# Causal attention in a fused decoder layer: one weighing matmul stream for all eight query tiles of a head pair, the softmax reciprocals applied to its result, and scores as plain fp32 products

## The chip, the cores and the metric

The kernel runs on one core of one Trainium2 chip. The metric is device time in microseconds (us) of the whole launch. The names of the engines are those of the profile: PE is TensorE (matmuls), PEld its weight loads, DVE is VectorE, ACT is ScalarE, POOL is GpSimd, SP the engine that only issues DMAs here.

## The reference, cut to what matters

One decoder layer: causal self-attention over 4 sequences of 1024 tokens, width 256, 16 heads of 64; cross-attention; a mixture of 8 experts. Only self-attention is touched.

```python
qkv = inputs @ W_qkv                                   # (4, 1024, 256) @ (256, 3072)
q, k, v = jnp.split(qkv, 3, axis=-1)                   # each to (b, l, H=16, D=64)
score = jnp.einsum('bihd,bjhd->bijh', q, k) / D ** 0.5
masked_score = score * mask + 1e+30 * (mask - 1.0)     # mask: lower triangle
wmat = jax.nn.softmax(masked_score, axis=2)
out = jnp.einsum('bijh,bjhd->bihd', wmat, v).reshape(b, l, H * D)
return out @ W_out
```

All of it is fp32.

## The kernel before

The whole layer is one program of four blocks in turn: `self_attention`, `token_groups` (output projection, cross-attention), `route`, `experts`. A block ends on all engines before the next begins.

`self_attention` works through NI = 32 head pairs n, eight for each of four sequences. The body for two pairs is a loop (`pairs`), with the first two and the last two pairs written out; `par` is n modulo 2 and picks between double buffers. Every engine has a list of instructions in a fixed order, written by hand, and semaphores between the engines. For one pair:

- **Projections** (`project`). q and k are 128 features (two heads of 64) by 1024 tokens, made in four pieces of 512 columns (K0, Q0, K1, Q1). Weights and inputs are split into a high and a low fp32r part, and a piece is six fp32r matmuls of 512 columns. v comes in V0 and V1, 16 plain fp32 matmuls of 128 columns in all.
- **Halves of q and k.** ACT copies each piece out of PSUM as its high fp32r part (`high`), DVE subtracts that from PSUM for the low part (`low`).
- **Scores** (`scores`), query tile t = 0 to 7 of 128 queries, against keys 0 to 128(t+1). The two heads lie on partitions 0 to 63 and 64 to 127, the halves of TensorE's rows, and write to the PSUM tiles S[0] and S[1]. A block of up to 512 keys (but never under 256) is three fp32r matmuls a head: low q by high k, high q by low k, high by high. Two bf16 matmuls a head add the causal mask.
- **Softmax.** DVE takes the row maximum (`row_max`), ACT the exponential into `prob` with the row sum (`expo`), DVE the reciprocal of the two sums (`inverse`), POOL multiplies the probabilities by it in place (`shares`), DVE transposes in blocks of 32 (`turn`).
- **Weighing** (`weigh`). Product of transposed probabilities with v, in tiles of 32 rows (keys) by 64 columns (one head): 8 such tiles fill the array. Each of c = 0 (query tiles 0 to 3) and c = 1 (query tiles 4 to 7) has its own run over the key tiles k, 32 matmuls a key tile. v lies four times in `vrep`, copied by 16 DMAs a pair.
- **Output.** ACT copies the result to `ob` (`put`), SP stores it to `OT` in DRAM.

For a query tile t above 3 the scores of one head fill S[h], so `scores(t)` waits until both exponentials of t-1 are done. For t below 4 tiles take turns in its two halves.

In an iteration for pair n, TensorE does K1 and Q1 of n, scores 2 and 3, weighing c = 1 of pair n-1 with scores 4 in its middle, scores 5, weighing c = 0 of n, scores 6, K0 and Q0 of n+1, scores 7, V0 and V1 of n+1, and scores 0 and 1 of n+1.

## Time and profile before

| what | value |
|---|---|
| median of three runs | 2257.88 us (2252.25 to 2261.18) |
| the profiled execution's own time | 2242.33 us |
| its span in the trace | 2240.7 us |
| self-attention in it | from 0 to about 1418 us |
| TensorE busy over the span | 80%, mean granted clock 0.907 |

A row gives busy time of an engine, and idle time before a group of instructions with what ended it. "issue" is idle time in which the engine waited for nothing that the profile shows. Matmuls of a group overlap, so "mean" is the length of one and not the pace at which they start. A plain fp32 product stands in the records as two matmuls, an fp32r, a bf16 product and a transpose as one.

### The profile page before, as it was taken

To read this page: it belongs to the slowest core of one execution; us is meant where nothing else is said; L and a number is where in the kernel's file an instruction comes from. 1 tells how busy PE (TensorE), PEld (TensorE's weight loads), DVE (VectorE), ACT (ScalarE), POOL (GpSimd) and SP (SyncE) were. 2 spreads that over 40 slices of the span, in tenths; PEclk is the share of its full clock that TensorE was granted. 3 is DMA by queue.
4 is the path that set the end of the run, shared out by engine and by line. 5 is a ranking of instruction groups with operands and counts; after the bars stand their busy time and mean duration, and the time that the engine had idled before them with its cause. 6 is when DMAs were issued, how large, how long until landed. Compare 5 with 4: busy or idle time off the path is not lost. (4 is left out here: it accounts for less than half of the span.)

```text
span 2240.7 us, 77446 instructions
## 1 busy us (share of the span) xinstructions
PE 1786.9 (80%) x33034; PEld 1406.7 (63%) x33035; DVE 1247.8 (56%) x2375; ACT 745.9 (33%) x1615; POOL 1259.7 (56%) x1098
## 2 busy tenths in 40 slices
PE   6778777877777787777777876799989960999997
PEld 5666666666666666666666665577766640577775
DVE  4656565665565566565656656377655650355554
ACT  3333433433333343343334333033433330122221
POOL 4676677676668666767766766234443426133332
PEclk8889898999998899998988988799999985999999
DMA  7322332242233223223322323111112016501110
GB/s 224 94 65 66 76 101 62 62 101 62 61 91 87 62 61 92 71 62 92 85 67 63 96 54 101 53 48 48 48 51 90 1 65 249 186 29 30 33 33 16
DMA packets 98828, 170.13 MB, mean 76 GB/s; under 512 B 13736, under 2 KB 58103, under 8 KB 98264
## 3 DMA queue, kind: packets, MB, share of 16 engines
q1 hardware_dynamic: 92952, 146.36, 23.8%
q0 software_dynamic: 5280, 13.80, 1.9%
q8 instruction: 268, 4.39, 0.8%
q10 hardware_dynamic: 288, 5.24, 0.5%
q14 instruction: 40, 0.33, 0.0%
HBM read 67.68 MB, written 31.49 MB: 44 GB/s over the span
## 5 line engine op out<-in xcount | busy, mean ns | idle before, releaser
L239 POOL TENSOR_SCALAR prob<-prob,inv 128x640 f32<-128x640 f32 (+7 forms) x512 | 876.0, 1724 | 430.9 <-DVE inv L476 430.9
L411 ACT ACTIVATE prob<-S,nmax 128x640 f32<-128x640 f32 (+7 forms) x512 | 374.8, 738 | 579.8 <-DVE nmax L471 579.8
L471 DVE TENSOR_REDUCE nmax<-S 128x1 f32<-128x640 f32 (+7 forms) x512 | 359.7, 743 | 326.8 <-PE S L317 326.5
L330 PE MATMUL O<-x2r,vrep 32*64 32x128 f32 x16384 | 298.0, 291 | 204.2 <-issue 103.7
L330 PEld LDWEIGHTS O<-x2r,vrep 32*64 32x64 f32 x16384 | 270.9, 149 | 228.5 <-issue 120.2
L483 DVE STREAM_TRANSPOSE x2r<-prob 128x640 f32<-128x640 f32 (+3 forms) x256 | 259.0, 1031 | 125.0 <-POOL prob L239 125.0
L483 DVE STREAM_TRANSPOSE turned<-prob 128x128 f32<-128x128 f32 (+3 forms) x256 | 126.3, 505 | 121.2 <-POOL prob L239 120.9
L330 PE MATMUL O<-turned,vrep 32*64 32x128 f32 (+2 forms) x8192 | 138.7, 277 | 62.9 <-issue 62.3
L312 PE MATMUL S<-kh,ql 64*128 64x512 f32 (+2 forms) x768 | 171.3, 442 | 17.3 <-ACT prob L411 15.8
L330 PEld LDWEIGHTS O<-turned,vrep 32*64 32x64 f32 x8192 | 127.4, 150 | 75.6 <-issue 74.2
L293 PE MATMUL O<-ot,wh 128*128 128x512 f32 x512 | 167.1, 409 | 0.0
L1445 PE MATMUL HP<-w,x2r 128*128 x312 | 150.0, 605 | 0.5 <-DVE x2r L1512 0.5
L312 PE MATMUL S<-kh,qh 64*128 64x512 f32 (+2 forms) x768 | 146.8, 378 | 0.0
L312 PE MATMUL S<-kl,qh 64*128 64x512 f32 (+2 forms) x768 | 145.4, 374 | 0.0
L1483 PE MATMUL YP<-w,x2r 128*128 x624 | 142.0, 381 | 1.3 <-DVE x2r L1527 0.9
L1483 PEld LDWEIGHTS YP<-w,x2r 128*128 128x128 f32 x624 | 119.1, 191 | 34.8 <-issue 20.7
L293 PE MATMUL O<-ot,wl 128*128 128x512 f32 x256 | 113.8, 445 | 32.2 <-issue 31.8
L287 PE MATMUL O<-wraw,xf 128*128 128x128 f32 x1024 | 124.9, 281 | 7.0 <-DMA xf<-in_xT 7.0
L287 PEld LDWEIGHTS O<-wraw,xf 128*128 128x128 f32 x1024 | 118.8, 195 | 9.8 <-issue 6.6
L745 POOL TENSOR_TENSOR sc<-sc,rc 128x1232 f32<-128x1232 f32 x32 | 71.6, 2248 | 91.4 <-DVE rc L1063 91.4
L418 ACT ACTIVATE ob<-O 128x512 f32<-128x512 f32 x64 | 38.2, 597 | 254.0 <-PE O L330 254.0
L312 PEld LDWEIGHTS S<-kh,ql 64*128 64x128 f32 x768 | 79.1, 202 | 62.6 <-ACT prob L411 30.0
(156 smaller groups left out, 2601.1 us busy)
## 6 DMA issues: line engine op xcount, KB each, us to landing
vrep<-v SPq DMA_DIRECT2D x512, 128.0 KB
attention_t<-ob SPq DMA_DIRECT2D x64, 256.0 KB, 2.3
ot<-attention_t SPq DMA_DIRECT2D x8, 2048.0 KB, 8.2
w<-in_ffn_W SPq DMA_DIRECT2D x16, 1024.0 KB, 9.7
wraw<-in_attn_W_qkv SPq DMA_DIRECT2D x64, 192.0 KB, 3.6
sorted_rows<-zero SPq DMA_DIRECT2D x1, 5148.0 KB, 18.8
x2r<-sorted_rows POOLq DMA_DIRECT2D x39, 132.0 KB, 2.4
xf<-in_xT SPq DMA_DIRECT2D x8, 512.0 KB, 5.2
```

Of the source, the lines that this page charges most:

```text
L239: pool.tensor_scalar(at, at, inv[:, t, h:h + 1], None, ALU.mult).then_inc(pn_ready, 1)
L287: mm = pe.matmul(bank[:, a * P:(a + 1) * P], xf[:, kt, t * P:(t + 1) * P], wraw[:, par, kt, 2, :], start=(kt == 0), stop=(kt == KT - 1))
L293: mm = pe.matmul(bank[:, :], w[:, par, kt, qk, :], x[:, kt, c * 512:(c + 1) * 512], start=(m == 0), stop=(m == len(terms) - 1))
L312: pe.matmul(S[h][:, at], q[rows, par, t * P:(t + 1) * P], k[rows, par, keys], start=(i == 0), stop=(i == 2))
L330: mm = pe.matmul(O[h * D:(h + 1) * D, a, first * 32:P], vrep[rows, par, q, k, h * D:(h + 1) * D], turned[c][rows, h, k, q, first:, :].rear ...
L411: act.activation(prob[:, h, PROB_AT[t]:PROB_AT[t] + (t + 1) * P], S[h][:, base:base + (t + 1) * P], ACT.Exp, bias=nmax[:, t, h:h + 1], acc ...
L418: act.activation(ob[:, c].rearrange("p (t a j) -> p t a j", a=4, j=32), O[:, :, 0:P].rearrange("p a (t j) -> p t a j", j=32), ACT.Copy).th ...
L471: dve.tensor_reduce(nmax[:, t, h:h + 1], S[h][:, base:base + (t + 1) * P], AX.X, ALU.max, negate=True).then_inc(max_ready, 1)
L483: dve.transpose(turned[t // 4][:, h, 0:t + 1, :, t % 4, :], prob[:, h, PROB_AT[t]:PROB_AT[t] + (t + 1) * P] .rearrange("p (k b j) -> p k b ...
L745: pool.tensor_tensor(pv, pv, rc[:, a].unsqueeze(2).to_broadcast([P, H, SC]), ALU.mult).then_inc(p_ready, 1)
L1445: mm = pe.matmul(HP[q % 2][:, c * 512:(c + 1) * 512], xsT[:, q % 2, i, :], w1[:, e, i, c * 512:(c + 1) * 512], start=(i == 0), stop=(i == ...
L1483: mm = pe.matmul(YP[:, 0:DM], hT[:, j, :], w2[:, e, j, :], start=(j == 0), stop=(j == FF // P - 1))
```

## The change

Five things change in `self_attention`, and one small one in what loads the first inputs of the next block.

1. q and k are kept as plain fp32, one copy each, by ACT (`keep`). `low` is gone from DVE. A score block is one plain fp32 matmul a head, and its width is no longer at least 256.
2. The transposed probabilities of all eight query tiles are kept for both heads, in `x2r` and a new tile `turned`, and `weigh` has one run over the key tiles, in which a matmul covers all query tiles from k on: 256, 224, 192, 160, 128, 96, 64, 32 columns for k = 0 to 7. It is 256 matmuls a pair and not 384. The order of the query tiles is mirrored in every second pair.
3. Probabilities are not multiplied. Once a pair, `inverse` takes all 16 reciprocals, POOL spreads them to 128 x 1024 in `ob` (`reciprocals`), TensorE turns these in eight transposes (`spread`), ACT copies them to `rb` (the input tile `xin` of the next block, `spread_copy`), and POOL multiplies the weighed result by them (`shares`).
4. The whole weighing of pair n-1 is done in the iteration of n, in parts before scores 4, 5 and 6. A transposition of a tile above 3 is two instructions, and the first of tile 4 waits for the end of the weighing before.
5. Projections come in the order V0, Q0 | K0, V1 around scores 7. `OT` is stored once a pair, in one DMA or (mirrored) in eight.

```diff
-        qh = sb("qh", [P, 2, L], F32R)
...
+        qs = sb("qs", [P, L])
+        ks = sb("ks", [P, L])
...
+        both = [x2r[:, :, :].rearrange("p t n -> p (t n)")[:, 0:8192], sb("turned", [P, 8192])]
...
+        rb = g_in["xin"][:, :, :].rearrange("p t n -> p (t n)")
...
+            def store(n, par):
+                sp.wait_ge(ob_ready, n + 1)
+                if par == 0:
+                    sp.dma_start(OT[n], ob[:, :, :].rearrange("p t i -> p (t i)")).then_inc(o_out[0], 16)
+                else:
+                    for t in range(LT):
+                        sp.dma_start(OT[n, :, t * P:(t + 1) * P], ob[:, LT - 1 - t]).then_inc(o_out[1], 16)
...
-            load_group(sp, d, OT, g_in["ot"], g_in["xin"], in_ready, 0, 0)
-            store(NI - 1, 1, 2 * NI)
+            load_ot(sp, OT, g_in["ot"], in_ready, 0, 0)
+            store(NI - 1, 1)
+            load_x_in(sp, d, g_in["xin"], in_ready, 0, 0)
...
-            def shares(n, t):
-                for h in range(2):
...
-                    at = prob[:, h, PROB_AT[t]:PROB_AT[t] + (t + 1) * P]
-                    pool.tensor_scalar(at, at, inv[:, t, h:h + 1], None, ALU.mult).then_inc(pn_ready, 1)
+            def reciprocals(n, par):
+                pool.wait_ge(inv_ready, n + 1)
+                wait(pool, o_out[1 - par], 8 * n + 8 if par == 1 else 64 * n)
...
+                pool.tensor_copy(ob[:, :, :].rearrange("p t (h d) -> p (t h) d", h=2),
+                                 inv[:, :, :].rearrange("p t h -> p (t h)").unsqueeze(2)
+                                 .to_broadcast([P, 2 * LT, D])).then_inc(rec_ready, 1)
+            def shares(n):
+                pool.wait_ge(put_ready, 2 * n + 2)
...
+                pool.tensor_tensor(at, at, rb, ALU.mult).then_inc(ob_ready, 1)
...
-                    n_cols = max(min(width - 512 * c, 512), 256)
+                    n_cols = min(width - 512 * c, 512)
...
-                    for i, (q, k) in enumerate(((ql, kh), (qh, kl), (qh, kh))):
-                        for h in range(2):
-                            rows = slice(h * D, h * D + D)
-                            pe.matmul(S[h][:, at], q[rows, par, t * P:(t + 1) * P], k[rows, par, keys],
-                                      start=(i == 0), stop=(i == 2))
+                    for h in range(2):
+                        rows = slice(h * D, h * D + D)
+                        pe.matmul(S[h][:, at], qs[rows, t * P:(t + 1) * P], ks[rows, keys], start=True, stop=True)
...
+            def spread(n, par, last=False):
+                pe.wait_ge(rec_ready, n + 1)
...
+                for at in range(LT):
+                    t = at if par == 0 else LT - 1 - at
+                    mm = pe.transpose(O[:, 2 + at // 4, (at % 4) * P:(at % 4 + 1) * P],
+                                      ob[:, t], ident[:, :])
...
+                                x, first, n_at = (near, 0, 8) if k < 4 else (far, 4, 4)
+                                if par == 0:
+                                    at, cols = slice(k - first, n_at), slice(k * 32, 256)
+                                else:
+                                    at, cols = slice(4 - first, 12 - k - first), slice(0, (8 - k) * 32)
+                                mm = pe.matmul(O[h * D:(h + 1) * D, a, cols],
                                                vrep[rows, par, q, k, h * D:(h + 1) * D],
-                                               turned[c][rows, h, k, q, first:, :].rearrange("p t j -> p (t j)"),
+                                               x[h][rows, at, k % 4, q, :],
...
                 project(n, par, K1)
+                if not first:
+                    spread(n - 1, 1 - par)
                 project(n, par, Q1)
...
+                before(0)
+                scores(n, 4)
+                before(1, 2)
+                scores(n, 5)
+                before(3, 4, 5, 6, 7)
+                scores(n, 6)
...
+            def spread_copy(n):
+                for c in range(2):
+                    act.wait_ge(r_ready, 2 * n + c + 1)
...
+                    act.activation(rb[:, c * 512:(c + 1) * 512], O[:, 2 + c], ACT.Copy).then_inc(rb_ready, 1)
...
-            def low(k, par, u):
...
+            def turn(n, par, t, h):
+                dve.wait_ge(p_ready, 16 * n + 2 * t + h + 1)
+                if t == 4 and h == 0:
+                    wait(dve, o_ready, n)
```

In the rows below, "O<-x2r,vrep" is the tile written and the tiles read, "64x128" the shape of the output, and "x127" a number of like instructions, each product counted once.

**POOL, one pair in steady state.** Before, the multiplications of query tiles 0 to 4, with the splitting of the next pair's weights between them (tiles 5 to 7 follow):

```order
L239 TENSOR_SCALAR prob<-prob,inv 128x128 [waits inv_ready]
L239 TENSOR_SCALAR prob<-prob,inv 128x128
L239 TENSOR_SCALAR prob<-prob,inv 128x256 [waits inv_ready]
L239 TENSOR_SCALAR prob<-prob,inv 128x256
L216 CAST wh<-wraw 128x2x128 [waits w_in0]
L218 TENSOR_TENSOR wl<-wraw,wh 128x2x128 [waits high_split]
L239 TENSOR_SCALAR prob<-prob,inv 128x384 [waits inv_ready]
L239 TENSOR_SCALAR prob<-prob,inv 128x384
L216 CAST wh<-wraw 128x2x128
L218 TENSOR_TENSOR wl<-wraw,wh 128x2x128 [waits high_split]
L239 TENSOR_SCALAR prob<-prob,inv 128x512 [waits inv_ready]
L239 TENSOR_SCALAR prob<-prob,inv 128x512
```

After, the whole of a pair:

```order
L251 COPY ob<-inv 128x1024 [waits inv_ready,o_out1]
L229 CAST wh<-wraw 128x2x128 [waits w_in0]
L231 TENSOR_TENSOR wl<-wraw,wh 128x2x128 [waits high_split]
L229 CAST wh<-wraw 128x2x128
L231 TENSOR_TENSOR wl<-wraw,wh 128x2x128 [waits high_split]
L259 TENSOR_TENSOR ob<-ob,xin 128x1024 [waits put_ready]
```

Sixteen instructions on the probabilities are gone; one that spreads the reciprocals (L251) stands at the front, and one on the result (L259) at the end.

**TensorE, from the scores of query tile 2 to the weighing.** Before (L312 scores, L317 mask, L330 the weighing of c = 1 of the pair before):

```order
L312 MATMUL S<-kh,ql 128x384 [waits p_ready]
L312 MATMUL S<-kh,ql 128x384
L312 MATMUL S<-kl,qh 128x384 x2
L312 MATMUL S<-kh,qh 128x384 x2
L317 MATMUL S<-maskq,identq 128x128 x4
L312 MATMUL S<-kh,ql 128x512 [waits p_ready]
L312 MATMUL S<-kh,ql 128x512
L312 MATMUL S<-kl,qh 128x512 x2
L312 MATMUL S<-kh,qh 128x512 x2
L317 MATMUL S<-maskq,identq 128x128 x4
L330 MATMUL O<-x2r,vrep 64x128 [waits lo_ready,v_ready,x_ready]
L330 MATMUL O<-x2r,vrep 64x128 x127
```

After (L350 are the eight transposes of `spread`, L331 scores, L335 mask, L367 the weighing), with Q1 (L313) between the transposes and the scores:

```order
L350 MATMUL O<-ident,ob 128x128 x7
L313 MATMUL O<-ot,wl 128x512
L313 MATMUL O<-ot,wh 128x512 x2
L313 MATMUL O<-ot,wl 128x512
L313 MATMUL O<-ot,wh 128x512 x2
L331 MATMUL S<-ks,qs 128x384 [waits p_ready]
L331 MATMUL S<-ks,qs 128x384
L335 MATMUL S<-maskq,identq 128x128 x4
L331 MATMUL S<-ks,qs 128x512 [waits p_ready]
L331 MATMUL S<-ks,qs 128x512
L335 MATMUL S<-maskq,identq 128x128 x4
L367 MATMUL O<-x2r,vrep 64x256 [waits qk_ready,rb_ready,v_in,x_ready]
```

The row L330 stands for 128 matmuls of 128 columns; after, 32 of 256 columns stand before scores 4, and the two heads take turns between `x2r` and `turned`. The weighing waits on ACT's copies of the reciprocals, and no more on DVE's low half.

**DVE, from the maxima of tile 4 to those of tile 7.** Before:

```order
L471 TENSOR_REDUCE nmax<-S 128x1 [waits s_ready] x2
L483 STREAM_TRANSPOSE turned<-prob 128x16x32 [waits pn_ready] x2
L476 RECIPROCAL inv<-sums 128x2 [waits p_ready]
L471 TENSOR_REDUCE nmax<-S 128x1 [waits s_ready] x2
L483 STREAM_TRANSPOSE x2r<-prob 128x20x32 [waits o_ready,pn_ready]
L483 STREAM_TRANSPOSE x2r<-prob 128x20x32 [waits pn_ready]
L476 RECIPROCAL inv<-sums 128x2 [waits p_ready]
L471 TENSOR_REDUCE nmax<-S 128x1 [waits s_ready] x2
L483 STREAM_TRANSPOSE x2r<-prob 128x24x32 [waits pn_ready] x2
L463 SCALAR_TENSOR_TENSOR kl<-O,kh 128x512 [waits hi_ready]
```

After:

```order
L510 TENSOR_REDUCE nmax<-S 128x1 [waits s_ready] x2
L525 STREAM_TRANSPOSE x2r<-prob 128x512 [waits o_ready,p_ready]
L527 STREAM_TRANSPOSE x2r<-prob 128x128
L525 STREAM_TRANSPOSE turned<-prob 128x512 [waits p_ready]
L527 STREAM_TRANSPOSE turned<-prob 128x128
L510 TENSOR_REDUCE nmax<-S 128x1 [waits s_ready] x2
L525 STREAM_TRANSPOSE x2r<-prob 128x512 [waits p_ready]
L527 STREAM_TRANSPOSE x2r<-prob 128x256
L525 STREAM_TRANSPOSE turned<-prob 128x512 [waits p_ready]
L527 STREAM_TRANSPOSE turned<-prob 128x256
L510 TENSOR_REDUCE nmax<-S 128x1 [waits s_ready] x2
```

The reciprocals and the two low halves (L463) are gone, each transposition above tile 3 is two rows (L525, L527), and its wait is for the exponential itself, and once for the end of the weighing.

## Rows read from the trace of the kernel before

**Rows 1.** The page, parts 1 and 3: engines, and the queue that fetches instructions.
```profile
span 2240.7 us, 77446 instructions
...
PE 1786.9 (80%) x33034; PEld 1406.7 (63%) x33035; DVE 1247.8 (56%) x2375; ACT 745.9 (33%) x1615; POOL 1259.7 (56%) x1098
...
q8 instruction: 268, 4.39, 0.8%
```

**Rows 2.** The line that copies `v`, L404: count, durations, first and last start.
```profile
L404 ACT ACTIVATE v<-O x64: 586/595/603, 10.8 to 1354.7; 128x512 f32<-128x512 f32 x64
```

**Rows 3.** Busy time in stretches: busy us and (count) of PE, PEld, DVE, ACT, POOL; PE clock.
```profile
400.00:800.00 400.00, 309.36 (x8395) 257.57 (x8393) 233.23 (x404) 153.22 (x369) 275.49 (x187) 0.89 0.29 74
...
1420.00:1700.00 280.00, 261.61 (x1348) 193.53 (x1348) 174.52 (x409) 91.01 (x159) 111.36 (x164) 0.97 0.17 57
```

**Rows 4.** The page, part 5: line, engine, names, forms, count | busy, mean | idle, releaser.
```profile
L239 POOL TENSOR_SCALAR prob<-prob,inv 128x640 f32<-128x640 f32 (+7 forms) x512 | 876.0, 1724 | 430.9 <-DVE inv L476 430.9
...
L330 PE MATMUL O<-x2r,vrep 32*64 32x128 f32 x16384 | 298.0, 291 | 204.2 <-issue 103.7
...
L330 PE MATMUL O<-turned,vrep 32*64 32x128 f32 (+2 forms) x8192 | 138.7, 277 | 62.9 <-issue 62.3
...
L312 PE MATMUL S<-kh,ql 64*128 64x512 f32 (+2 forms) x768 | 171.3, 442 | 17.3 <-ACT prob L411 15.8
```

**Rows 5.** The same groups by shape, 50 to 1390 us: what ended TensorE's idle time.
```profile
L330 PE MATMUL O<-x2r,vrep 32*64 32x128 f32 x9920 | 210.7, 321 | 113.7 <-DVE ql L463 88.2 <-issue 25.1
...
L293 PE MATMUL O<-ot,wl 128*128 128x512 f32 x246 | 109.3, 444 | 32.2 <-issue 31.8
```

**Rows 6.** Timeline of TensorE in one head pair: start, length, instructions [idle before].
```profile
704.56 3.84 PE L287 MATMUL O<-wraw,xf 128*128 128x128 f32 x32
...
718.14 2.89 PE L330 MATMUL O<-x2r,vrep 32*64 32x128 f32 x182 [1.35 <-DVE ql L463]
...
722.60 1.37 PE L330 MATMUL O<-x2r,vrep 32*64 32x128 f32 x74 [1.57 <-issue]
...
727.37 1.89 PE L330 MATMUL O<-x2r,vrep 32*64 32x128 f32 x128 [1.18 <-issue]
...
731.39 1.52 PE L330 MATMUL O<-x2r,vrep 32*64 32x64 f32 x90 [2.14 <-issue]
...
735.16 2.15 PE L330 MATMUL O<-turned,vrep 32*64 32x128 f32 x148
...
739.10 1.36 PE L330 MATMUL O<-turned,vrep 32*64 32x64 f32 x108 [1.80 <-issue]
...
740.73 0.39 PE L312 MATMUL S<-kl,qh 64*128 64x512 f32 x2
...
740.96 0.40 PE L312 MATMUL S<-kh,qh 64*128 64x512 f32 x2
```

**Rows 7.** Groups by shape over the whole span: prices for what is added.
```profile
L471 DVE TENSOR_REDUCE nmax<-S 128x1 f32<-128x1024 f32 x62 | 73.0, 1219 | 21.0 <-PE S L317 21.0
...
L411 ACT ACTIVATE prob<-S,nmax 128x1024 f32<-128x1024 f32 x62 | 69.0, 1114 | 68.2 <-DVE nmax L471 68.2
...
L1472 PE MATMUL HT<-x2r 128*128 128x128 f32 x312 | 40.5, 273 | 0.8 <-ACT x2r L1496 0.8
...
L218 POOL TENSOR_TENSOR ot<-xf,ot 128x1024 fp32r<-128x1024 f32 x6 | 14.1, 2350 | 0.5
...
L216 POOL CAST ot<-xf 128x1024 fp32r<-128x1024 f32 x6 | 6.2, 1039 | 0.0
```

**Rows 8.** Timeline of the end of attention; the last row is from the DMA issues.
```profile
1393.76 1.11 ACT L411 ACTIVATE prob<-S,nmax 128x1024 f32<-128x1024 f32 x1
...
1403.33 5.90 PE L330 MATMUL O<-x2r,vrep 32*64 32x128 f32 x261 [11.99 <-DVE x2r L483]
...
1419.66 4.45 PE L779 MATMUL M<-ctxT,wk 128*128 128x308 f32 x8 [3.83 <-PEq L48]
...
xin<-in_x SPq DMA_DIRECT2D x8, 512.0 KB, 9.1
```

More of the change, by code:

```diff
@@ L340, in _ @@
                 if u in (V0, V1):
-                    pe.wait_ge(x_in[u - V0], 16)
+                    pe.wait_ge(x_in[u // V1], 16)
                 else:
-                    pe.wait_ge(split0, 2 + u)
+                    pe.wait_ge(split0, 1 + u)
                 project(0, 0, u)
-            scores(0, 0, 0)
-            scores(0, 0, 1)
+            scores(0, 0)
+            scores(0, 1)
             def iteration(n, par, first, last):
+                before = (lambda *tiles: None) if first else (lambda *tiles: weigh(n - 1, 1 - par, tiles))
                 if first:
@@ L390, in _ @@
[L390 removed]
+            pe.wait_ge(rb_ready, 2 * NI)
+            weigh(NI - 1, 1, range(LT))
         @block.scalar
         def _(act):
[L394 to L398 removed]
@@ L426, in _ @@
                 act.activation(xh[:, :, cols], xf[:, :, cols], ACT.Copy).then_inc(high0, 1)
-            for count, u in enumerate((V0, V1, K0, Q0)):
+            for u in (V0, Q0, K0, V1):
                 if u in (V0, V1):
-                    values(0, u, count + 1)
+                    values(0, u)
                 else:
-                    high(0, 0, u, count + 1)
+                    keep(0, u)
             def iteration(n, par, first, last):
                 expo(n, 0)
+                if not first:
+                    spread_copy(n - 1)
@@ L448, in iteration @@
-                expo(n, 7)
+                    values(n + 1, V0)
+                    keep(n + 1, Q0)
+                expo(n, 7, (0,))
                 if not last:
-                    values(n + 1, V0, 6 * n + 6 + V0 + 1)
-                    values(n + 1, V1, 6 * n + 6 + V1 + 1)
+                    keep(n + 1, K0)
+                expo(n, 7, (1,))
+                if not last:
+                    values(n + 1, V1)
             pairs(act, iteration)
-            put(NI - 1, 1)
+            spread_copy(NI - 1)
@@ L456, in _ @@
+            put(NI - 1)
         @block.vector
         def _(dve):
[L458 to L466 removed]
@@ L492, in _ @@
                 dve.tensor_tensor(xl[:, :, cols], xf[:, :, cols], xh[:, :, cols], ALU.subtract).then_inc(split0, 1)
-            low(0, 0, K0)
-            low(0, 0, Q0)
             def iteration(n, par, first, last):
+                if not first:
+                    inverse(n - 1)
                 row_max(n, 0, 0)
-                if not first:
-                    inverse(n - 1, 7)
                 row_max(n, 0, 1)
```

282 lines of the change are left out of this document (130 added, 152 removed).

## The prediction

> **What bounds the kernel now.** I read the page first, then busy time by stretch, then the groups of TensorE with what ended their idle time, then the timeline of one head pair. TensorE has the most busy time and every other engine stands far below it [rows 1]. Attention takes most of the span: 64 copies of `v`, two a pair, begin between 10.8 and 1354.7 us, so a pair takes (1354.7 - 10.8) / 31 = 43.3 us [rows 2]. In 400 us of it TensorE is busy for 309, 77%, POOL for 275, DVE for 233, ACT for 153 [rows 3]. So TensorE works 33.5 us of a pair and idles 9.8. The groups say where: 103.7 + 62.3 us of "issue" ahead of the weighing, 5.2 a pair; 15.8 us for an exponential, 0.5 a pair [rows 4]; 88.2 us for DVE's low half of q, which is queued behind a transposition that waits for POOL, 2.8 a pair; and 31.8 us ahead of L293, 1.0 a pair, the loop's jump every second pair [rows 5]. That is 9.5 of the 9.8. The bound is TensorE with its own gaps, not POOL.
>
> What "issue" is: the instruction queue moved 268 packets, 4.39 MB, for 66,069 matmuls and weight loads, that is 16.4 KB a packet and 66 bytes an instruction, some 250 instructions a packet [rows 1]. In the timeline 128 matmuls with their loads begin at 727.37, run 1.89 us, and the next begin at 731.39; from there to 739.10 lie 90 + 16 + 148 matmuls (the 16 are scores 5), two packets in 7.71 us [rows 6]. So where TensorE eats instructions fast, 256 of them cost about 3.9 us, whatever their own work.
>
> The clock: 0.89 granted between 400 and 800 us, 0.97 in the token stage [rows 3]. With levels 1 and 0.5 that is 22% of the time at 1.2 GHz, 9.5 us of a pair; at 77% busy it costs 3.7 us a pair.
>
> **The change, part by part** (us a pair; the sum is against a pair of 43.3).
>
> *Scores.* Before, a head has 4864 columns a pair (256, 256, 384, 512, 768, 768, 896, 1024), three times 14,592. Two 512-column fp32r matmuls, one a head, begin 0.23 us after the last two [rows 6], 0.45 ns a column for both heads: 6.6 us. After, 4608 columns once. A plain fp32 product of 128 columns is two records; 32 records take 3.84 us with the last one's tail of 0.28 [rows 6], so 0.22 us a product and 1.74 ns a column. If the two heads run at once as in fp32r: 8.0 us, **+1.4**. If they ran one after the other: 16.0, +9.4. Nearest row: the weighing is plain fp32 in eight array tiles, and 182 of its 128-column records take 2.89 us, 14.3 ns each less the tail [rows 6], against 111 ns in the full array; so fp32 tiles do overlap, almost eightfold. I take +1.4.
>
> *Weighing.* 512 records for 768, the same columns in sum. 128 columns cost 14.3 ns a record; 108 records of 64 and 32 columns take 1.36 us with a tail of 0.27, 10.1 ns [rows 6], so narrow ones sit on a floor; 96 between, 12. Wider ones I scale with their width: 28.6, 25.0, 21.5, 17.9. After: 64 x (28.6 + 25.0 + 21.5 + 17.9 + 14.3 + 12 + 10.1 + 10.1) = 8.9 us; before, 64 x 150.2 = 9.6. **-0.7**; if strided operands of 32-column pieces read slower, up to +1.
>
> *Instruction fetch.* The weighing goes from 1536 to 1024 instructions, six packets to four. Wide matmuls eat slowly: the first three key tiles, with scores 4 and 5 among them, use under two packets in about 9 us and need no wait. The last five are 640 instructions, 2.5 packets or 9.8 us, for 4.2 us of work; one packet lies ready. That leaves about 2.4 (1.5 to 5, by where a packet ends). From 5.2: **-2.8**. The jump stays.
>
> *Transposes of the reciprocals.* Eight, at 40.5 / 312 = 0.13 us [rows 7], and hand-overs: **+1.2**. They wait for POOL's spreading copy (1.04 us by its nearest row [rows 7]) after `inverse`; ahead of them TensorE has scores 0 and 1 (384 columns, 0.7, and masks, 0.5) and K1 (1.4), about 2.6 us. Hidden, with 1 us to spare; what is late next otherwise is Q1 and all behind it. ACT's two copies (0.6 each [rows 2]) hide under Q1 and scores 2; queued behind them are the exponentials of tile 1.
>
> *POOL.* 876 us of multiplications, 27.4 a pair [rows 4], become one copy (1.04) and one product (2.35) [rows 7]. POOL was busy beside TensorE; its share in the end is the wait of 2.8 for the low half, which goes. So do `low` (DVE) and the wait of transpositions on POOL.
>
> *New waits.* (a) After scores 7: maximum 1.22, exponential 1.11 [rows 7], the copy of K0 that now stands between the heads on ACT (0.60, by `v`'s of the same shape [rows 2]), exponential 1.11, hand-overs 0.3, 4.4 us, against K0 (six fp32r matmuls at 0.23, 1.4) and V1 (half of 3.84) on TensorE, 3.3 [rows 6]. Before, V0 and V1 covered about as much as the chain without a copy in it. 1.0. (b) Scores 4 wait for exponentials of tile 3 behind one key tile only: 0.6. (c) The transposition of tile 4 waits for the end of the weighing and stands ahead of the maxima of tile 6 on DVE: about 2 us of DVE against scores 6, V0 and Q0: 0.3. Together 1.9, in place of 2.8 + 0.5: **-1.4**.
>
> *Clock.* Less idle time and less time at all; I take the cost from 3.7 to 3.0, **-0.7** (bounds: nothing, and -2).
>
> *Stores and weights.* A product for POOL, then up to eight DMAs on SP, must land before the next spreading copy overwrites `ob`: some 12 us from `put` to there; hidden. `spread_values` waits behind them with half a pair of slack. Splitting of weights comes earlier than before: nothing.
>
> Sum: +1.4 - 0.7 - 2.8 + 1.2 - 1.4 - 0.7 = -3.0 us a pair, 40.3. Over 31 pairs -93.
>
> *The ends.* Before, 24.8 us pass from the last exponential's end at 1394.87 to the token stage's first matmul [rows 8]. After: reciprocals and turns 4.3, the whole weighing of 1024 instructions 16, `put` 1.2, product 2.35, eight stores about 4, and only then the load of `xin`, 9.1 to landing [rows 8], and the block's end 1.5: 38.5, **+13.7**. The first pair has no weighing and had 256 matmul records: -5. Together +9.
>
> Sum: -93 + 9 = -84 against the profiled execution's 2242.33, which lies 15.5 us (0.7%) below the median of 2257.88. The same -84 from the median: **2174**.
>
> **The rivals.**
> 1. *The heads' products follow one another in part.* A product is two records, h0 h0 h1 h1. If records begin strictly in order, the second of h0 holds back the first of h1, and each query tile pays half a product more, that of its last block: (128 + 256 + 384 + 512) x 2 columns at 0.87 ns = 2.2 us a pair, 70 in all: 2244. Against it: in the weighing the same order of two records a product gives 14.3 ns a record, where strict waiting would give about 55 (half of 111). For it: no 64-row fp32 matmul stands in the trace. The Trainium skill, "TensorE: Matmul & The Clock Gate", Part 3 on row/col tiling, says that matmuls keep program order in start and end and that only weight loads are pulled ahead; by that this rival would come true.
> 2. *Slower: the fp32 products of the two heads do not overlap.* +9.4 and not +1.4, 8.0 a pair more on the path, 2174 + 31 x 8 = 2422. It decides from 2.7 us a pair on: if the overlap hides less than two thirds of the second head. For it: four passes where three were, and no row of this shape. Against it: fp32r does it in this shape [rows 6], fp32 in another.
> 3. *Nothing won: waits take the place of the gaps.* Fetch still costs 4 (+1.6), the chain of maxima and exponentials, with a copy more in it, costs 0.7 more, the clock's cost stays (+0.7): -3.0 becomes 0 and with the ends 2265.
> 4. *More won.* No stall for packets and the clock's cost halved: another -3.4 a pair, 2070.
>
> **How the numbers follow.** Forecast 0.58 (own range 2105 to 2225), rival 1 0.12, rival 2 0.08, rival 3 0.14, rival 4 0.08. A measurement of this kernel tells 0.5%, 11 us, from no change. Faster takes the forecast, rival 4, half of rival 1 and some of 3: 0.76; same 0.10; slower 0.14. The range leaves out rival 2, the upper part of rival 3 and the lowest of rival 4: 2085 to 2255.
>
> **What would show it.** Copies of `v` about 40 us apart a pair. Records of one head's scores beginning within 10 ns of the other's, 512 columns of both in 0.9 us (rival 1: 1.3; rival 2: 1.8). "issue" ahead of L367 near 2.4 us a pair. DVE's low half gone from TensorE's waits, ACT's exponential at 1 to 2 us a pair in its place. First matmul of the token stage some 39 us after the last exponential. The forecast is wrong if scores take over 10 us a pair, if TensorE waits for the reciprocals or their copies, or if the granted clock falls below 0.87.

## The result, and the profile after

| | before | after |
|---|---|---|
| median, us | 2255.07 (2250.22 to 2261.18) | 2066.53 (2061.10 to 2071.54, four runs) |
| ratio of the medians | | 0.916 (0.913 to 0.920) |
| span of the profiled execution, us | 2240.7 | 2069.9 |
| one head pair, us | 43.35 | 37.8 |

The kernel is faster by 8.4%, 188.5 us. The forecast was 84 us, its range ended at 2085: the direction was right, the size was not, and the time came out at what rival 4 ("more won", chance 0.08) had given. Between the two spans lie 170.8 us and not 188.5, since the profiled execution of before (2242.33 us) lies below all four runs of the table and the one of after (2071.54) is the longest of its four; so 18 of the missed 104 us are in no place of these two traces.

The page after, parts 1, 3 and 5 (against [rows 1, 4]):

```profile
span 2069.9 us, 59303 instructions
...
PE 1766.1 (85%) x24330; PEld 1281.1 (62%) x24331; DVE 1164.6 (56%) x2279; ACT 773.7 (37%) x1679; POOL 496.5 (24%) x652
...
q8 instruction: 216, 3.54, 0.7%
...
L331 PE MATMUL S<-ks,qs 64*128 64x512 f32 (+3 forms) x1536 | 349.1, 567 | 47.0 <-ACT prob L449 46.0
L367 PE MATMUL O<-x2r,vrep 32*64 32x256 f32 (+4 forms) x8192 | 315.2, 296 | 55.1 <-issue 54.3
L367 PE MATMUL O<-turned,vrep 32*64 32x256 f32 (+4 forms) x8192 | 316.0, 296 | 8.4 <-issue 8.4
...
L525 DVE STREAM_TRANSPOSE x2r<-prob 128x512 f32<-128x512 f32 (+3 forms) x256 | 152.1, 594 | 151.6 <-PE O L367 151.6
...
L259 POOL TENSOR_TENSOR ob<-ob,xin 128x1024 f32<-128x1024 f32 x32 | 75.2, 2350 | 642.1 <-ACT ob L463 642.1
L313 PE MATMUL O<-ot,wh 128*128 128x512 f32 x512 | 180.9, 432 | 16.8 <-issue 16.8
L313 PE MATMUL O<-ot,wl 128*128 128x512 f32 x256 | 123.3, 482 | 35.2 <-issue 35.2
```

The copies of `v`, and the same 400 us as in [rows 2, 3] (busy us and count of PE, PEld, DVE, ACT, POOL, the granted clock):

```profile
L442 ACT ACTIVATE v<-O x64: 587/598/607, 10.2 to 1181.7; 128x512 f32<-128x512 f32 x64
```

```profile
400.00:800.00 400.00, 348.02 (x7082) 254.70 (x7079) 239.39 (x429) 182.61 (x436) 64.54 (x65) 0.92 0.33 83
```

A pair takes (1181.7 - 10.2) / 31 = 37.8 us, 5.55 less; the forecast was 3.0 less. TensorE works 32.9 us of it (33.5 before) and idles 4.9 (9.8 before). The "issue" ahead of the weighing went from 166 us to 54.3 + 8.4, 5.2 a pair to 2.0. The wait for DVE's low half, 88.2 us [rows 5], is gone; the exponential ahead of the scores has 46.0, 1.4 a pair, where it had 15.8. DVE's new wait for the end of the weighing is long, 151.6 us, but TensorE does not wait for DVE behind it. POOL is at 24%. The queue of instructions moved 52 packets fewer, 1.6 a pair, where the weighing alone lost two packets' worth: the experiments below show that the count also depends on the loop.

TensorE after, in one pair (start, length, instructions, idle before):

```profile
602.95 1.99 PE L331 MATMUL S<-ks,qs 64*128 64x512 f32 x8
604.77 0.28 PE L335 MATMUL S<-maskq,identq 64*128 64x128 bf16 x4
...
613.08 0.77 PE L313 MATMUL O<-ot,wl 128*128 128x512 f32 x1 [2.69 <-issue]
...
616.68 0.79 PE L313 MATMUL O<-ot,wh 128*128 128x512 f32 x1 [1.13 <-issue]
617.27 1.91 PE L350 MATMUL O<-ident,ob 128*128 128x128 f32 x8
...
624.17 0.42 PE L367 MATMUL O<-turned,vrep 32*64 32x256 f32 x1
624.39 0.37 PE L367 MATMUL O<-x2r,vrep 32*64 32x256 f32 x1
...
624.44 0.37 PE L367 MATMUL O<-turned,vrep 32*64 32x256 f32 x1
624.61 0.37 PE L367 MATMUL O<-x2r,vrep 32*64 32x256 f32 x1
...
638.34 0.18 PE L367 MATMUL O<-x2r,vrep 32*64 32x32 f32 x1 [2.06 <-issue]
```

Scores 7 (1024 keys, two heads) begin at 602.95 and their mask at 604.77: 0.91 us for 512 keys of both heads, the forecast's 0.9. Eight records of the weighing begin together and the next eight 0.215 us later, 26.9 ns a record of 256 columns (forecast 28.6). In this pair one stop for instructions is left in the weighing, near its end (2.06 us), where there had been four [rows 6]. New is that the stop at the loop's jump (2.69) is followed by a second (1.13), with K1 between them slow: an fp32r matmul there takes 0.77 us, and 0.40 at full clock.

The end of attention (against [rows 8]):

```profile
1215.69 1.11 ACT L449 ACTIVATE prob<-S,nmax 128x1024 f32<-128x1024 f32 x1
...
1219.20 1.97 PE L350 MATMUL O<-ident,ob 128*128 128x128 f32 x8 [5.93 <-POOL ob L251]
...
1221.95 0.66 PE L367 MATMUL O<-x2r,vrep 32*64 32x256 f32 x1 [0.78 <-ACT xin L458]
...
1237.22 1.09 ACT L463 ACTIVATE ob<-O 128x512 f32<-128x512 f32 x2 [15.42 <-PE O L367]
...
1240.85 3.66 SPq L143 DMA_DIRECT2D attention_t<-ob  x8
1244.55 0.43 SPq L607 DMA_DIRECT2D xin<-in_x  x1
...
1248.99 1.36 PE L817 MATMUL M<-ctxT,wk 128*128 128x308 f32 x2 [11.86 <-PEq L48]
```

From the last exponential's end (1216.80) to the token stage 32.2 us pass, 7.4 more than before.

### The profile page after: what moved, and what is told of

It is laid out like the page before. It is cut to its first block and busy times, and to the rows that moved or that the text cites. A ratio compares the mean times of both kernels' runs of the same rounds, so it can differ in the third digit from the quotient of the medians.

```text
span 2069.9 us, 59303 instructions
## 1 busy us (share of the span) xinstructions
PE 1766.1 (85%) x24330; PEld 1281.1 (62%) x24331; DVE 1164.6 (56%) x2279; ACT 773.7 (37%) x1679; POOL 496.5 (24%) x652
## 5 line engine op out<-in xcount | busy, mean ns | idle before, releaser
L331 PE MATMUL S<-ks,qs 64*128 64x512 f32 (+3 forms) x1536 | 349.1, 567 | 47.0 <-ACT prob L449 46.0
L367 PE MATMUL O<-x2r,vrep 32*64 32x256 f32 (+4 forms) x8192 | 315.2, 296 | 55.1 <-issue 54.3
L367 PE MATMUL O<-turned,vrep 32*64 32x256 f32 (+4 forms) x8192 | 316.0, 296 | 8.4 <-issue 8.4
L367 PEld LDWEIGHTS O<-x2r,vrep 32*64 32x64 f32 x8192 | 269.2, 133 | 53.7 <-issue 35.5
L367 PEld LDWEIGHTS O<-turned,vrep 32*64 32x64 f32 x8192 | 268.9, 133 | 34.2 <-issue 34.2
L331 PEld LDWEIGHTS S<-ks,qs 64*128 64x128 f32 x1536 | 139.5, 203 | 174.9 <-issue 99.1
L525 DVE STREAM_TRANSPOSE x2r<-prob 128x512 f32<-128x512 f32 (+3 forms) x256 | 152.1, 594 | 151.6 <-PE O L367 151.6
L259 POOL TENSOR_TENSOR ob<-ob,xin 128x1024 f32<-128x1024 f32 x32 | 75.2, 2350 | 642.1 <-ACT ob L463 642.1
L313 PE MATMUL O<-ot,wh 128*128 128x512 f32 x512 | 180.9, 432 | 16.8 <-issue 16.8
L313 PE MATMUL O<-ot,wl 128*128 128x512 f32 x256 | 123.3, 482 | 35.2 <-issue 35.2
L525 DVE STREAM_TRANSPOSE turned<-prob 128x512 f32<-128x512 f32 (+3 forms) x256 | 145.7, 569 | 0.0
L313 PEld LDWEIGHTS O<-ot,wh 128*128 128x128 f32 x512 | 107.6, 210 | 45.1 <-issue 26.0
L838 PE MATMUL M<-wo,ot 128*128 128x256 f32 x512 | 115.3, 379 | 0.0
L251 POOL COPY ob<-inv 128x1024 f32<-128x1024 f32 x32 | 33.2, 1038 | 340.6 <-DVE inv L515 340.6
L838 PEld LDWEIGHTS M<-wo,ot 128*128 128x128 f32 x512 | 95.9, 190 | 13.1
```

Source lines behind the costliest of these rows:

```text
L259: pool.tensor_tensor(at, at, rb, ALU.mult).then_inc(ob_ready, 1)
L313: mm = pe.matmul(bank[:, :], w[:, par, kt, qk, :], x[:, kt, c * 512:(c + 1) * 512], start=(m == 0), stop=(m == len(terms) - 1))
L331: pe.matmul(S[h][:, at], qs[rows, t * P:(t + 1) * P], ks[rows, keys], start=True, stop=True)
L367: mm = pe.matmul(O[h * D:(h + 1) * D, a, cols], vrep[rows, par, q, k, h * D:(h + 1) * D], x[h][rows, at, k % 4, q, :], start=(k == 0 and q ...
L525: ins = dve.transpose(near[h][:, at, 0:min(t + 1, 4)], x[:, 0:min(t + 1, 4)])
L838: mm = pe.matmul(m[:, 0:DM], ot[:, i, a * P:(a + 1) * P], wo[:, i, :], start=(i == 0), stop=(i == PAIRS - 1))
```

## The experiments

All edits are to the changed kernel, but for the three called "before". A pair is the distance between the first and the last copy of `v`, over 31; the ratio is to the kernel before on the same chip.

| run | median, us | ratio (95%) | pair, us | packets |
|---|---|---|---|---|
| changed kernel again | 2064.17 | 0.919 (0.917 to 0.921) | 37.7 | 216 |
| weighing cut, parts in a row | 2283.67 | 1.017 (1.014 to 1.020) | 44.0 | 280 |
| weighing cut, tiles first | 2278.34 | 1.014 (1.010 to 1.018) | 43.7 | 280 |
| cut for k = 0 and 1 only | 2160.48 | 0.963 (0.960 to 0.965) | 40.5 | 248 |
| score blocks of 128 | 2103.66 | 0.935 (0.932 to 0.937) | 38.5 | 234 |
| scores done twice | 2291.75 | 1.022 (1.020 to 1.024) | 44.4 | 219 |
| loop of four pairs | 2034.76 | 0.905 (0.901 to 0.908) | 36.7 | 196 |
| middle pairs written out | 2000.71 | 0.890 (0.886 to 0.894) | 35.5 | 181 |
| scores 6 earlier | 2049.08 | 0.911 (0.908 to 0.913) | 37.0 | 216 |
| copy of K0 later | 2062.85 | 0.915 (0.912 to 0.918) | 37.7 | 216 |
| written out, scores 6 earlier | 1990.59 | 0.886 (0.884 to 0.888) | 35.1 | 181 |
| before, plain fp32 scores | 2258.74 | 1.004 (1.002 to 1.007) | 43.7 | 280 |
| before, no multiplications | 2174.25 | 0.966 (0.963 to 0.968) | 41.7 | 268 |
| before, loop of four pairs | 2225.80 | 0.990 (0.987 to 0.993) | 42.8 | 261 |

**The changed kernel again**, for the scatter.

> The changed kernel once more, beside the other runs of this group, as their base. Both theories: about 2066 us, 0.916 of the kernel before.

2064.17, with 55.8 + 8.2 us of "issue" ahead of L367. What is read from the one trace holds for the other.

**The weighing cut back to 384 products a pair**, everything else as changed. Each product of k < 4 is cut at query tile 4. First with both parts one after the other on one array tile:

```diff
+                                parts = ((at, cols),)
+                                if k < 4:
+                                    mid = at.start + (128 - cols.start) // 32
+                                    parts = ((slice(at.start, mid), slice(cols.start, 128)),
+                                             (slice(mid, at.stop), slice(128, cols.stop)))
+                                for at, cols in parts:
```

> The changed kernel with each weighing matmul of the first four key tiles cut in two at query tile 4: the same columns, 384 products a pair as before the change and not 256. Theory P (the weighing was paid by the instruction: packets of 256 instructions at 3.9 us, and a restart of the array after each stop) expects two more packets a pair: idle time by issue ahead of the weighing from 2.0 to about 5 us a pair, and 0.5 to 1 us more of busy time, so 3 to 4.5 us a pair, 2160 to 2205 us. Theory H (the gain came from taking POOL and its waits out of the way, the array's columns being the same) expects no more than 1 us a pair, 2066 to 2100 us.

then with the loop over the parts outside that over the eight array tiles, so that no tile gets two products running:

> The same cut as in the first split (384 weighing products a pair, the same columns), but all eight array tiles get their first part before any gets its second, so no tile has two products in a row, as in the kernel before. Theory P (price by the packet of 256 instructions, and restarts): +3 to +4.5 us a pair against the changed kernel, 2160 to 2205 us; the rest of what the first split cost was two products in a row on one tile. Rival T (instructions cost little, the first split paid for the order of tiles alone): under +1 us a pair, below 2100 us.

2283.67 and 2278.34, some 75 us above the range that theory P gave in both expectations, and far from the rivals: the order of the tiles is worth nothing that can be told. With two packets a pair more the kernel stands 214 us above the changed one, and 1.4 to 1.7% above the kernel before. The queue moved 64 packets more for 16,384 matmuls and weight loads more: 256 of them make a packet. Page of the second, parts 3 and 5, and its copies of `v`:

```profile
q8 instruction: 280, 4.59, 0.8%
...
L373 PE MATMUL O<-x2r,vrep 32*64 32x128 f32 (+1 forms) x12288 | 391.1, 263 | 140.3 <-issue 138.6
L373 PE MATMUL O<-turned,vrep 32*64 32x128 f32 (+1 forms) x12288 | 396.5, 263 | 44.0 <-issue 43.8
```

```profile
L448 ACT ACTIVATE v<-O x64: 586/597/605, 10.4 to 1363.9; 128x512 f32<-128x512 f32 x64
```

A pair is 5.9 us longer. "issue" has 182.4 us, 5.7 a pair, so 3.7 are plain stops. Another 2.5 are in what counts as busy, and the other groups give 0.3 back. I summed, from the records' starts, the time from each weighing record to the next start, at most the record's own length: 12.2 us a pair here, 9.8 in the changed kernel. Of these 2.5 (12.21 less 9.76), about 1.0 is the array's (the paces by width: 26.9, 20.6, 16.9, 14.1, 12.5, 11.1 and 10.0 ns for 256, 192, 160, 128, 96, 64 and 32 columns; 224 taken as 23.7), 0.3 the clock, and about 0.8 is the stops again: at each one the last record's own 0.25 us drains with nothing behind it, and there are 4.3 stops a pair for 1.2. The last 0.4 I can't place. How much of the price shows as idle time varies: in the first cut "issue" has only 141.8 us, 40 less than in the second, at the same time.

**One packet a pair in place of two**: the same cut for k = 0 and 1 only. Those are the wide products, where two halves cost the array about the same as the whole (14.1 x 2 for 26.9).

```diff
-                    if k < 4:
+                    if k < 2:
```

> The cut of the weighing products at query tile 4 for the first two key tiles alone (tile after tile as in the second split): 64 products, 256 instructions and so one packet more a pair, the same columns. By the paces of full-clock records (14.1 ns for 128 columns, 12.5 for 96, 3.36 ns a 32 columns above) the array itself needs 0.3 us a pair more. Theory P: one packet, 3 to 3.5 us a pair, 2160 to 2175 us, half of what the whole split cost. Theory S (narrow products' starts are the price, so the cuts of key tiles 2 and 3 into 64 and 32 columns cost most): 0.3 to 1 us a pair, 2075 to 2100 us.

```profile
q8 instruction: 248, 4.06, 0.8%
...
L373 PE MATMUL O<-x2r,vrep 32*64 32x128 f32 (+1 forms) x10240 | 349.5, 273 | 89.1 <-issue 87.7
L373 PE MATMUL O<-turned,vrep 32*64 32x128 f32 (+1 forms) x10240 | 353.1, 274 | 34.2 <-issue 33.8
```

2160.48, 96 us above the changed kernel and less than half of what the other cut cost; a pair takes 2.7 more. One packet costs 2.7 to 3.0, two cost 5.9 to 6.7 (by the pair in the trace, by the median over 32 pairs). The price goes with the instructions, and so with the packets: the array's share here is 0.3.

That the stops are waits for packets stands in the records of the instruction queue, where each packet (16,384 bytes) has its own start and end. Between 50 and 1100 us the changed kernel has 31 stops of over 0.5 us ahead of the weighing; TensorE goes on 1.36 us (median; 1.29 to 1.49 in the middle four fifths) after the last packet's end. In the cut kernel it is 1.41 us over 85 stops. At moments taken at random the last packet's end lies 2.9 us back, 0.7 to 8.3. The 26 stops at the loop's jump end the same way, 1.52 us after a packet.

**Instructions added where TensorE is slow**: score blocks of 128 keys, 192 instructions a pair more, same columns.

```diff
-                for c in range((width + 511) // 512):
-                    n_cols = min(width - 512 * c, 512)
+                for c in range(width // 128):
```

> The changed kernel with score blocks of 128 keys and not up to 512: the same columns, 72 score products a pair and not 24, so 192 instructions more (0.75 of a packet) in stretches where TensorE works slowly on each. If every packet costs the 3.35 us that the split of the weighing cost, wherever it lies: +2.5 us a pair, about 2145 us. If a packet costs only where the array eats faster than packets come, and is free under slow matmuls: the starts alone, under 0.5 us a pair, 2065 to 2080 us.

2103.66, +39.5 us, between the two expectations: 1.2 a pair by the medians and 0.8 by the traces, for 0.75 of a packet, so 1.0 to 1.6 a packet. (The queue counted 18 packets more, not 24.) The stops ahead of the weighing rose from 62.7 to 92.7 us, though no weighing instruction was added: a packet spent earlier is missing later. That is about half of what a packet costs in the weighing. Part of it may be fetched under the scores' long products. But the stops ahead of L313, at the jump, fell from 52.0 to 34.8 us in this run, the second one being gone, and without that gain of 17 us a packet would have come to 1.7 to 2.4 us; so it is not shown that the half is due to the cover of slow matmuls.

**The scores' work doubled**, with 96 instructions a pair more:

```diff
+                        for _ in range(2):
```

> The changed kernel with every score product issued twice (the second overwrites the first, so only the price is doubled, 8.3 to 9 us of full-clock work a pair). If TensorE bounds each stretch: +8.5 to +10 us a pair, 2330 to 2380 us. If the chain from scores to maxima to exponentials bounds the stretch of tiles 4 to 7, nearly the same, since scores stand in that chain too; if packets bound, less: part of the work lies under their fetch, +6 us a pair, 2250 us. Should the two heads not overlap, a block of 512 keys takes 1.7 us a pair of products and the sum is +16 us a pair, 2560 us.

2291.75, +227.6 us, 7.1 a pair; L331's busy time rose from 349.1 to 606.8 us, 8.1 a pair. The time lies between what was expected if TensorE bounds every stretch (2330 us at least) and if packets do (2250). Most of the added work shows, so TensorE's work is the bound and little of it hides in a wait. That less than the whole shows goes with a clock of 0.950 and with the second stop after the jump, which is gone (28.4 us ahead of L313 for 52.0); the two are not told apart.

**The loop's jump.** First four pairs to a loop body in place of two, in the changed kernel and in the one before, then the 28 middle pairs written out on all engines but SP and POOL.

```diff
-            with eng.Fori(1, NI // 2 - 1) as m:
-                body(2 * m, 0, False, False)
-                body(2 * m + 1, 1, False, False)
+            with eng.Fori(0, (NI - 4) // 4) as m:
+                for i in range(4):
+                    body(4 * m + (2 + i), i % 2, False, False)
```

> The changed kernel with four pairs in the body of TensorE's, ACT's and DVE's loop and not two, so 7 passes and not 14. Theory J (the jump back costs TensorE a stop of some 2.9 us and another of 1.7, and the low clock that follows them) expects 7 jumps less at 4.5 to 6 us, 30 to 40 us off, 2025 to 2035 us. Rival (the stop at the jump is the one that any packet costs there, or lies under the chain of the softmax): less than 10 us off, 2056 to 2066.

> The kernel before with four pairs in the loop body, so 7 jumps and not 14. If a jump costs the same as in the changed kernel (29 us for seven): 2210 to 2220 us. If its stop lies under a wait there (POOL's): less than 10 us off.

```diff
+            for m in range(1, NI // 2 - 1):
```

> The changed kernel with the 28 middle pairs of TensorE, ACT and DVE written out, no loop and no jump on them (SP's and POOL's loops stay). Theory J: seven jumps less gave 29 us, so fourteen give 55 to 60: 2005 to 2012 us. Rival: long straight code costs something of its own, or packets fall worse: 2030 us or more.

Seven jumps fewer gave 29 us in the changed kernel, as expected, and 24 in the one before (fewer than expected), 4.2 and 3.4 a jump; no jump gave 65, somewhat more than expected. The page and the window of the written-out one:

```profile
q8 instruction: 181, 2.97, 0.6%
...
L367 PE MATMUL O<-x2r,vrep 32*64 32x256 f32 (+4 forms) x8192 | 316.8, 295 | 39.4 <-issue 38.6
L367 PE MATMUL O<-turned,vrep 32*64 32x256 f32 (+4 forms) x8192 | 317.4, 296 | 31.5 <-issue 31.3
L313 PE MATMUL O<-ot,wh 128*128 128x512 f32 x512 | 160.5, 395 | 0.0
L313 PE MATMUL O<-ot,wl 128*128 128x512 f32 x256 | 113.1, 442 | 0.0
```

```profile
400.00:800.00 400.00, 359.43 (x7407) 267.06 (x7413) 266.00 (x482) 203.40 (x494) 71.00 (x75) 0.98 0.38 94
```

The stops ahead of L313 are gone (52.0 us), and so is its time at low clock: 56.5 of 195 us of K and Q ran at 1.2 GHz between 50 and 1100 us in the changed kernel, none of 180 here. So the low clock of K1 and Q1 comes with the two stops at the jump, and 65 us is their price together, 2.0 a pair, against 1 us a pair that the idle time of before showed. With the 14 jumps 35 packets are gone, 2.5 a jump, though the work is the same: a jump makes the queue move packets again (in the kernel before, 7 packets went with 7 jumps). Where the packets end moves with every edit, and the second stop with it: it is gone with doubled scores and with blocks of 128.

**The order before the scores of tile 6**: the last three key tiles, which eat a packet and a half in about 4 us, go behind scores 6.

```diff
-                before(3, 4, 5, 6, 7)
+                before(3, 4)
                 scores(n, 6)
+                before(5, 6, 7)
```

> The changed kernel with scores 6 ahead of the last three key tiles and not behind all. Theory P: a slow stretch between two fast ones lets a packet arrive, so up to 1.5 us a pair less of issue ahead of the weighing, 2020 to 2050 us, unless the chain (weighing's end, transposition of tile 4, maxima and exponentials of tile 6, scores 7) takes it back: after the end of the weighing only V0 and Q0, 3.4 us, cover a chain of 5. Then 2065 to 2090 us.

```profile
L331 PE MATMUL S<-ks,qs 64*128 64x512 f32 (+3 forms) x1536 | 318.1, 524 | 75.3 <-ACT prob L450 75.3
L367 PE MATMUL O<-x2r,vrep 32*64 32x256 f32 (+3 forms) x8192 | 313.5, 295 | 6.4 <-issue 5.5
L367 PE MATMUL O<-turned,vrep 32*64 32x256 f32 (+3 forms) x8192 | 314.9, 295 | 4.2 <-issue 4.2
```

The stops fell from 62.7 to 9.7 us, and only 15 us were won: the wait for an exponential grew by 29 us, and 37.4 us of a new wait stand ahead of V0, for ACT's `put`, which comes later now. So the waits took back more (66 us) than the stops gave (53), and what was won is the clock: the scores at 1.2 GHz fell from 61.9 to 4.6 us between 50 and 1100 us. The time is at the upper end of theory P's range. The number of packets is the same, 216: it is where they are eaten that changed.

**The copy of K0 behind both exponentials of tile 7**, for wait (a) of the prediction.

```diff
-                expo(n, 7, (0,))
-                if not last:
-                    keep(n + 1, K0)
-                expo(n, 7, (1,))
+                expo(n, 7)
+                if not last:
+                    keep(n + 1, K0)
```

> The changed kernel with ACT's copy of K0 behind both exponentials of tile 7 and not between them. If that copy holds scores 0 by its 0.6 us as priced, and nothing waits for K0 sooner: -0.6 us a pair, 2045 us; but scores 0 also wait for the copy of K0 itself, which then comes last: 0 to +0.3 us a pair, 2064 to 2075 us.

2062.85, nothing. Scores 0 wait less for the exponential then, but as long in all, since they wait for the copy itself: 27.0 us of 50.0 ahead of L331 are put down to it.

**Written out, and scores 6 earlier**, both edits.

> The changed kernel with the middle pairs written out and scores 6 ahead of the last three key tiles, both at once. If the two gains stand in different stops (the jump's, the weighing's) they add: 65 + 16 us, about 1985 us (ratio 0.883). If the jump's stop was what let packets run ahead or fall behind in the weighing, less than the better one alone: 2000 us or more.

1990.59 us, the fastest of all: 11.4% under the kernel before, some 3.5% under the changed one. Apart they gave 65 and 15 us, together 74. The two do add, or nearly. The bound is then TensorE's work (352 of 400 us at clock 0.98), with waits of 80.4 us for the exponential and 35.5 for `put`.

**Before, with plain fp32 scores alone**: `low`, the low halves, the second and third products of a block and the padding of narrow blocks are gone, the rest is as it was.

```diff
-                    for i, (q, k) in enumerate(((ql, kh), (qh, kl), (qh, kh))):
+                    for h in range(2):
```

> The kernel before with the scores of the change and nothing else: q and k copied once by ACT as plain fp32, no low halves, one fp32 product a head and block, width not padded to 256. Theory: TensorE's scores cost 1.0 to 1.4 us more a pair; the wait ahead of the weighing stays, since a transposition held by POOL ended it and not the low half itself; so +15 to +45 us, 2260 to 2290 us. Rival (the low halves were the wait): -1 to -2 us a pair, 2190 to 2215 us.

```profile
L326 PE MATMUL O<-x2r,vrep 32*64 32x128 f32 (+1 forms) x16384 | 283.6, 280 | 195.7 <-issue 137.1 <-DVE x2r L472 58.0
L326 PE MATMUL O<-turned,vrep 32*64 32x128 f32 (+3 forms) x8192 | 125.7, 260 | 62.0 <-issue 61.6
```

2258.74, +9 us, just under the expected range. The scores take 9.7 us a pair for 8.4, of which 1.0 is work and 0.3 the clock; the wait of 88.2 us for the low half becomes one of 46.4 for DVE's transposition (50 to 1390 us), and 32.7 us more of "issue" take up the rest: the weighing may eat its instructions sooner and stand for them longer, but the queue also moved 12 packets more here, with 1536 matmuls and loads fewer, and the two are not told apart.

**Before, without POOL's multiplications**: the result is not divided by the sums.

```diff
-                    at = prob[:, h, PROB_AT[t]:PROB_AT[t] + (t + 1) * P]
-                    pool.tensor_scalar(at, at, inv[:, t, h:h + 1], None, ALU.mult).then_inc(pn_ready, 1)
```

> The kernel before without POOL's multiplications of the probabilities (left out: the division by the sum; transpositions follow the exponentials at once), everything else as before. Theory W (POOL held the weighing back by the 2.8 us of wait, and the low clock of the weighing came from it): -3 to -4 us a pair, 2120 to 2155 us. Theory P (packets of instructions pace the weighing, and an earlier begin only meets the next packet sooner): -0.5 to -1.5 us a pair, 2200 to 2230 us.

```profile
L326 PE MATMUL O<-x2r,vrep 32*64 32x128 f32 (+1 forms) x16384 | 265.9, 267 | 163.0 <-issue 151.4 <-DVE x2r L479 6.8 <-DVE ql L459 4.4
L326 PE MATMUL O<-turned,vrep 32*64 32x128 f32 (+3 forms) x8192 | 137.4, 277 | 64.1 <-issue 64.1
```

2174.25, -75 us by the medians, 58 in the spans, between the two expectations. The waits for DVE fell from 88 to 11 us, and "issue" rose from 166.0 to 215.5: of the 2.4 us a pair that were opened, 1.5 were closed by stops for instructions. What remained came with a higher clock in the weighing: 102.8 of its 320 us at 1.2 GHz before (50 to 1100 us), 60.4 of 310 here. More than half of that went back to K, Q and the scores, whose time at 1.2 GHz grew: over all of TensorE the low clock cost 3.7 us a pair before and 3.3 here.

## Why the prediction was wrong, step by step

**The step that failed is the price of the merged weighing**: "Weighing" -0.7 and "Instruction fetch" -2.8, together -3.5 a pair. Undone on the chip, it is 5.9 a pair in the trace (and 6.7 by the medians). The prediction had a better number in hand: it read that 256 instructions cost about 3.9 us in the weighing, whatever their own work. Two packets by that price are 7.8, too much by a third, since the 3.9 hold work that stays. It then priced only the idle time that the profile calls "issue", and the columns. Against these two terms the cut kernel shows 3.7 of stops (forecast 2.8) and 1.0 of the array's pace (forecast 0.7); the rest, 1.5 less the 0.3 given back elsewhere, had no term: the last record drains at each stop (0.8), the clock (0.3), and 0.4 that is not placed.

Between before and after, per pair, the weighing's records went from 11.1 to 9.6 us at full clock, its stops from 5.2 to 2.0, and what the low clock costs in it from 2.1 to 0.2. The last is not the merge's doing: with the merge undone it is 0.4. It came with the other edits, and the "Clock" line below shows where it went.

With 2.4 us a pair too little in this step, 31 pairs make 73 of the 104 us missed. 18 are the two medians against the two profiled executions, 7 the ends, and the remaining few the other terms, which nearly cancel: all that is not the merge was forecast at +0.5 a pair, and the kernel with the weighing cut stands at 43.7 against 43.35, +0.3.

**The other terms**, per pair, forecast and found:

- Scores +1.4: found +1.0 at full clock (7.4 to 8.4), masks -0.2. Rivals 1 and 2 fall: 512 keys of both heads take 0.91 us, and not 1.3 or 1.8. Rival 1 took the records to stand as h0 h0 h1 h1. They don't: in the weighing they alternate between `x2r` and `turned`, that is between the heads, eight within 50 ns on the eight array tiles and then eight again, and the scores' records begin in twos, 7 ns apart, every 0.43 us. The Trainium skill, "TensorE: Matmul & The Clock Gate", Part 3 on row/col tiling, has matmuls keep program order in start and end. This trace shows nothing against that: with the records in this order it does not hold the second head back.
- Transposes +1.2: +0.8 at full clock (1.91 us for eight in the pair shown, most of it at low clock; the low clock adds 0.4 a pair). TensorE waited for POOL's spreading copy once only, at the end.
- Waits -1.4: -1.9. The low half's 2.8 are gone, the exponential has 1.4 and was given "1 to 2". Of the three new waits, (a) is real, but the copy's place is not its cause, as its experiment shows; (b) was not looked at alone; (c), DVE's transposition of tile 4, waits 151.6 us in all and holds nobody on TensorE.
- "The jump stays": it did not. Its idle time went from 1.0 to 1.6, a second stop having come behind the first, with more of K1 and Q1 at low clock (18.4 of 156 us before, 56.5 of 195 after, 50 to 1100 us).
- Clock -0.7, from 3.7 to 3.0: 178.7 us of TensorE's records ran at 1.2 GHz before and 166.8 after between 50 and 1100 us, over 24.2 and 27.8 pairs, half of which is 3.7 and 3.0. The sum is right and its parts are not: the weighing gained 1.9, and K, Q, the transposes and V lost 1.2 of it. With the merge undone it is 3.4, so the merge has 0.4 of the 0.7.
- POOL at nothing but the wait: the multiplications alone were worth 1.7 us a pair in the trace of before without them. In the sum that gain and the fetch term share the same time, since 1.5 of the 2.4 us that POOL's wait gave up went to stops for instructions.
- Stores and weights at nothing: no row after shows TensorE waiting for them.
- The ends +9: by the spans less 31 pairs, 896.8 became 898.4, +1.6. The tail is +7.4, not +13.7: `xin` landed within 4.4 us of its issue and not in 9.1. The rest of the way (weighing 15.3 us, copy and product, stores 3.7) is as reckoned.

**The rivals and the range.** Rival 4 named 2070 us, by "no stall for packets" and half of the clock's cost gone. Neither came: 2.0 us of stops are left, the clock's cost fell from 3.7 to 3.0, and the saving is in the packets' full price. So its time is right by luck in part. Rival 3's terms add up to 2267 and not to 2265, on which nothing hangs. The range was built on waits that might come in place of the gaps, and had nothing on the near side for a gap that costs more than its idle time.

**What stays open.** The path of the reciprocals (copy, transposes, product) was not tried alone, and the merge was undone in the changed kernel but not made alone in the kernel before. By subtraction, the change without the merge costs 29 us by the medians (2278.34 against 2249.57), of which the scores are 9 and POOL's multiplications -75, so some 95 us would be the new path, the single run of the weighing over all query tiles, the order and the ends together; since these edits share their time with the stops, that is no price of one of them. Why a packet costs 1.0 to 1.6 us ahead of the weighing and 2.7 to 3.4 in it is not shown: cover by slow matmuls and the moved stop at the jump both fit. The cuts add matmuls and weight loads together, so they don't tell which of them counts. And no run separates the low clock behind a stop from the stop.

## What to carry to other kernels

Where short matmuls run faster than their instructions arrive, count instructions and not columns: multiply the packets saved by the time that the trace shows from one packet's worth of instructions to the next. That is the upper bound (7.8 us here, 5.9 to 6.7 found), and the idle time called "issue" is too little (3.7). Time that one edit frees ahead of such a stretch is in good part given back to it (1.5 of 2.4 us), so count a removed wait in full only where the stops for instructions are gone. When a sum is built from idle rows, hold it against the pace of the whole stretch (here 3.9 us for 256 instructions) before a range is drawn.

## What the runs showed of the hardware

- A packet of 16,384 bytes holds 256 matmuls and weight loads of TensorE (64 packets for 16,384 of them). It costs 2.7 to 3.4 us where it is eaten fast, 1.0 to 1.6 where it is spent on score blocks cut shorter. TensorE goes on some 1.4 us after the packet has landed.
- A loop's jump costs 3.4 to 4.6 us in place: in the pair shown a stop of 2.7 and a second of 1.1, with matmuls at 1.2 GHz around them. In the changed kernel it also costs 2.5 packets moved again. Writing out 28 pairs, 14 jumps less, gave 65 us, 4.6 a jump.
- Eight fp32 tiles of 32 by 64 take a record every 26.9 ns at 256 columns and every 10.0 ns at 32: from 96 columns down a record costs 10 to 12.5 ns, nearly whatever its width.
